# Other times for the wkv units, the rows and the choice of rows, four units of batch 1 in attention, scores turned by TensorE, and down products with h's low part last

### What does this kernel compute?

```python
x = x + attention(layernorm(x))          # linear attention with relu(q), relu(k), 32 wide heads
# wkv over time, for each channel; k = layernorm(x), v = ctx
def step(carry, kv_t):
    p, q, o = carry
    no = max(o, u + kt); A = exp(o - no); E = exp(u + kt - no)
    y = (A * p + E * vt) / (A * q + E)
    no2 = max(w + o, kt); A2 = exp(w + o - no2); E2 = exp(kt - no2)
    return (A2 * p + E2 * vt, A2 * q + E2, no2), y
x = x + wkv(w, u, layernorm(x), ctx)
# FFN on chosen tokens only
xn = layernorm(x)
scores = xn @ w_r + b_r
idx = top_k(scores, 512)
h = gelu(xn[idx] @ w1 + b1)              # 1024 -> 4096
x = x + zeros.at[idx].set(h @ w2 + b2)   # 4096 -> 1024
```

### Which lines change?

SIDE_UNITS is 20: attention carries the first four units of batch 1 besides the 16 of batch 0, with a unit at every 11 ticks where it was 14, and the steps of a unit stand closer together. In the FFN stage batch 1's units begin with the fifth. The leads are 22, 27 and 27 places where they were 13, 15 and 17, the norm of every batch stands six places ahead of its FFN, and the gather stands six places ahead of its statistics where it was four. The scores are no longer stored and loaded by DMA as a broadcast: TensorE turns each of the eight score columns, broadcast along the free axis, and ScalarE copies the result from PSUM. From the third on, the loads of y's rows are issued by ScalarE behind the stores of rows. In the first half of a chunk's down products, all but the last chunk, the passes with h's high part of all four tiles go first and those with the low part last.

```diff
+SIDE_UNITS = UNITS + 4
 CH = 8
 FPC = 4
 PLACES = 16
-LEADS = (0, 13, 15, 17)
+LEADS = (0, 22, 27, 27)
...
-        UNIT_AT = [TICKS + 4 + 14 * U for U in range(UNITS)]
-        ROW_AT = [UNIT_AT[15] + 22 + 5 * t for t in range(TT)]
+        UNIT_AT = [TICKS + 4 + 11 * U for U in range(SIDE_UNITS)]
+        ROW_AT = [UNIT_AT[SIDE_UNITS - 1] + 20 + 5 * t for t in range(TT)]
...
             def side(tick):
-                for U in range(UNITS):
-                    row, cols = U // 2 * P, slice(U % 2 * HALF, U % 2 * HALF + HALF)
-                    if tick == (UNIT_AT[0] - 2 if U == 0 else UNIT_AT[U - 1] + 5):
+                for U in range(SIDE_UNITS):
+                    row, cols = (U // 16 * KT + U % 16 // 2) * P, slice(U % 2 * HALF, U % 2 * HALF + HALF)
+                    if tick == (UNIT_AT[0] - 2 if U == 0 else UNIT_AT[U - 1] + 4):
+                        if U == 16:
+                            sp.wait_ge(kt_stored, 16 * 16)
                         if U:
                             sp.wait_ge(relus, 2 * U)
                             sp.wait_ge(own_set, U)
@@ -319,14 +322,14 @@
                             sp.wait_ge(kt_stored, 8 * 16)
                             sp.wait_ge(w_lo_ready, 16)
                         sp.dma_start(k, kT_dram[row:row + P, cols]).then_inc(k_in, 16)
-                    if tick == (UNIT_AT[0] - 2 if U == 0 else UNIT_AT[U - 1] + 11):
+                    if tick == (UNIT_AT[0] - 2 if U == 0 else UNIT_AT[U - 1] + 8):
...
             def unit(U, r):
-                column = U // 2
+                column = U % 16 // 2
                 if r == 0:
                     dve.wait_ge(k_in, 16 * U + 16)
                     dve.wait_ge(top_carried, U + 1)
@@ -526,7 +529,6 @@
                 if r == 1:
                     dve.wait_ge(topped, U + 1)
                     dve.scalar_tensor_tensor(k, top[:, 0:HALF], w_col[:, column:column + 1], k, ALU.add, ALU.subtract).then_inc(gapped, 1)
...
-        score_stored, scores_in, ranked = m.common_sem("score_stored"), m.common_sem("scores_in"), m.common_sem("ranked")
+        scores_turned, scores_shared, ranked = m.sem("scores_turned"), m.sem("scores_shared"), m.common_sem("ranked")
...
-        FIRST = -LEADS[1] - 2
+        FIRST = -6
...
-            return wkv_at(a) + XN_AT if a else FIRST
+            return a * BATCH - 6
+
+        def first_unit(a):
+
+            return SIDE_UNITS - 16 if a == 1 else 0
 
         def unit_at(U):
             return 11 * U // 2
 
         def row_at(t):
-            return unit_at(15) + 18 + 9 * t // 4
+            return unit_at(15) + 21 + 9 * t // 4
 
         SCORE_AT = row_at(7) + 2
-        RANK_AT = SCORE_AT + 3
+        RANK_AT = SCORE_AT + 4
         ORDER_AT = RANK_AT + 5
-        GATHER_AT = ORDER_AT + 5
-        NORM_AT = GATHER_AT + 4
-        XN_AT = NORM_AT + 3
+        GATHER_AT = ORDER_AT + 6
+        NORM_AT = GATHER_AT + 6
...
-            def load_row_y(a, t):
-                if t == 0:
-                    sp.wait_ge(num_ready, 16 * (a + 1))
-                    for s in range(2):
-                        sp.wait_ge(y_stored[s], a * 8 * 16)
-                if t >= 2:
-                    sp.wait_ge(row_ready, a * 8 + t - 1)
-                sp.dma_start(row_y[t % 2], y_dram[a * T:(a + 1) * T, :].rearrange("(p t) c -> p t c", t=TT)[:, t, :]).then_inc(row_y_in[t % 2], 16)
-
-            def share_scores(a):
-                sp.wait_ge(score_step, 2 * (a + 1))
-                sp.dma_start(score_dram[a * T:(a + 1) * T].rearrange("(p t) -> p t", p=P), score[:]).then_inc(score_stored, 16)
-                sp.wait_ge(score_stored, 16 * (a + 1))
+            def load_first_row_y(a, t):
                 for s in range(2):
-                    sp.wait_ge(y_stored[s], a * 8 * 16)
-                sp.dma_start(all_scores, score_dram[a * T:(a + 1) * T].rearrange("(a n) -> a n", a=1).to_broadcast([P, T])).then_inc(scores_in, 16)
+                    sp.wait_ge(y_stored[s], (a * 8 - 2) * 16)
+                sp.wait_ge(num_ready, 16 * (a + 1))
+                sp.dma_start(row_y[t], y_dram[a * T:(a + 1) * T, :].rearrange("(p t) c -> p t c", t=TT)[:, t, :]).then_inc(row_y_in[t], 16)
...
-                load_k(16 + s)
-                load_v(16 + s)
+                load_k(SIDE_UNITS + s)
+                load_v(SIDE_UNITS + s)
...
-                    for U in range(14):
+                    for U in range(first_unit(a), 14):
                         if w == unit_at(U) + 5:
                             load_k(a * 16 + U + 2)
                         if w == unit_at(U + 1) + 6:
                             load_v(a * 16 + U + 2)
                     for t in range(TT):
-                        if w == (row_at(0) - 5 if t < 3 else row_at(0) - 1 if t == 3 else row_at(t - 4) + 2):
+                        if w == (row_at(0) - 6 if t < 3 else row_at(0) - 3 if t == 3 else row_at(t - 4) + 4):
                             load_row_x(a, t)
-                        if w == (row_at(0) - 1 if t < 2 else row_at(t - 2) + 1):
-                            load_row_y(a, t)
+                        if t < 2 and w == row_at(0) - 3:
+                            load_first_row_y(a, t)
                     if w == row_at(7) + 1 and a + 1 < B:
                         for s in range(2):
                             load_k(a * 16 + 16 + s)
                             load_v(a * 16 + 16 + s)
-                    if w == SCORE_AT + 1:
-                        share_scores(a)
...
             def store_row(a, t):
                 act.wait_ge(row_ready, a * TT + t + 1)
                 act.dma_start(out[a * T:(a + 1) * T, :].rearrange("(p t) c -> p t c", t=TT)[:, t, :], row_x[t % 4]).then_inc(row_stored[t % 4], 16)
+                if t + 2 < TT:
+                    act.dma_start(row_y[t % 2], y_dram[a * T:(a + 1) * T, :].rearrange("(p t) c -> p t c", t=TT)[:, t + 2, :]).then_inc(row_y_in[t % 2], 16)
+
+            def spread_scores(a, half):
+                act.wait_ge(scores_turned, a * 2 - 1 + half)
+                if half == 0:
+                    for s in range(2):
+                        act.wait_ge(y_stored[s], (a * 8 - 2) * 16)
+                act.activation(all_scores.rearrange("p (n t) -> p t n", t=TT)[:, half * 4:half * 4 + 4, :],
+                               hy_ps[:, 3, :].rearrange("p (t n) -> p t n", n=P), ACT.Copy).then_inc(scores_shared, 1)
...
+                    for half in range(2):
+                        if w == SCORE_AT + 2 + half:
+                            spread_scores(a, half)
...
-                if a:
-                    dve.wait_ge(score_stored, a * 16)
+                if a > 1:
+                    dve.wait_ge(scores_turned, (a - 1) * 2)
...
             def row_rank(a, t):
                 if t == 0:
-                    dve.wait_ge(scores_in, a * 16 + 16)
+                    dve.wait_ge(scores_shared, a * 2)
...
+            def down_high(number, t, tiles):
+
+                pe.wait_ge(down_in[0], (number + 1) * 16)
+                if number:
+                    pe.wait_ge(added, number * 8 + t - 3)
+                for f in tiles:
+                    pe.wait_ge(h_hi_ready, number * FPC + f + 1)
+                    cols = slice(f % 2 * HALF, f % 2 * HALF + HALF)
+                    for part in range(2):
+                        pe.matmul(o_ps[:, t, :], h_hi[:, f, t * P:(t + 1) * P], down_w[:, 0, f // 2, part, cols],
+                                  start=f == 0 and part == 0, stop=False)
+
+            def down_low(number, t):
+
+                pe.wait_ge(h_lo_ready, number * FPC + FPC)
+                for f in range(FPC):
+                    cols = slice(f % 2 * HALF, f % 2 * HALF + HALF)
+                    mm = pe.matmul(o_ps[:, t, :], h_lo[:, f, t * P:(t + 1) * P], down_w[:, 0, f // 2, 0, cols],
+                                   start=False, stop=f == FPC - 1)
+                mm.then_inc(down_done, 1)
+
             def turn_y(V):
-                if V % 16 == 0 and V:
+                if V in (SIDE_UNITS, 34, 50):
                     pe.wait_ge(xt_lo, V // 16 * ST)
+                if V in (32, 48):
+                    pe.wait_ge(scores_shared, V // 16 * 2 - 2)
                 pe.wait_ge(y_ready, V + 1)
-                if V:
+                if V > SIDE_UNITS:
                     pe.wait_ge(y_evac, V)
                 for t in range(HALF // P):
                     mm = pe.transpose(hy_ps[:, 3, t * P:(t + 1) * P], own_v[:, V % 2, t * P:(t + 1) * P], ident[:])
                 mm.then_inc(y_turned, 1)
+
+            def turn_scores(a, half):
+                pe.wait_ge(score_step, 2 * (a + 1))
+                if half == 0:
+                    pe.wait_ge(y_evac, 16 * (a + 1))
+                else:
+                    pe.wait_ge(scores_shared, a * 2 - 1)
+                for t in range(4):
+                    mm = pe.transpose(hy_ps[:, 3, t * P:(t + 1) * P], score[:, half * 4 + t:half * 4 + t + 1].to_broadcast([P, P]), ident[:])
```

(86 more changed lines are left out.)

13 lines of the change are left out of this document (5 added, 8 removed).

### What did one profiled run look like?

The page is one execution under the profiler, slowest core; times in us unless marked ns, Lnnn a source line. Parts: engine busy times, 40 slices in busy tenths (PEclk is TensorE's granted clock), DMA queues, the critical chain, the costliest instruction groups (busy, mean ns, idle before and its releaser), DMA issues. The chain is left out here.

```text
span 3258.8 us, 43077 instructions
## 1 busy us (share of the span) xinstructions
PE 3127.5 (96%) x17152; PEld 2716.6 (83%) x17152; DVE 1902.3 (58%) x3022; ACT 974.0 (30%) x1718; POOL 427.9 (13%) x253
## 2 busy tenths in 40 slices
PE   7999999999999999999996999899998999999998
PEld 7998789988899887998785887778876888778887
DVE  5336564477844678535857776587757875631111
ACT  3322123322233222321114552245413553011110
POOL 2432222100221102221030000100001000110000
PEclk9999999999999999999997999999998999999999
DMA  7766657665576555677547667666695766755552
GB/s 282 282 247 244 220 197 271 243 229 181 171 280 260 212 209 162 244 284 282 194 149 259 242 239 300 244 242 230 226 350 180 264 250 241 286 225 207 194 194 103
DMA packets 222998, 759.05 MB, mean 233 GB/s; under 512 B 18128, under 2 KB 116688, under 8 KB 171216
## 3 DMA queue, kind: packets, MB, share of 16 engines
q1 hardware_dynamic: 146640, 693.36, 57.3%
q10 hardware_dynamic: 70528, 46.15, 4.4%
q0 software_dynamic: 5632, 16.80, 1.3%
HBM read 580.05 MB, written 188.78 MB: 236 GB/s over the span
## 5 line engine op out<-in xcount | busy, mean ns | idle before, releaser
L58 PE MATMUL att_ps<-att_w,att_act_hi 128*128 128x256 f32 x2048 | 584.8, 286 | 0.0
L59 PE MATMUL att_ps<-att_w,att_act_hi 128*128 128x256 f32 x2048 | 579.7, 283 | 0.0
L60 PE MATMUL att_ps<-att_w,att_act_lo 128*128 128x256 f32 x2048 | 579.2, 283 | 0.0
L58 PE MATMUL mix_o_ps<-mix_down_w,mix_h_hi 128*128 128x512 f32 x1024 | 410.0, 400 | 39.5 <-issue 21.1
L58 PE MATMUL att_ps<-att_act_hi,att_w 128*128 128x512 f32 x1024 | 406.0, 397 | 15.5 <-POOL att_act_lo L733 6.2
L58 PE MATMUL mix_hy_ps<-mix_xT_hi,mix_up_w 128*128 128x512 f32 x1024 | 403.9, 394 | 8.4 <-DVE mix_xT_lo L1709 8.4
L60 PE MATMUL mix_o_ps<-mix_down_w,mix_h_lo 128*128 128x512 f32 x1024 | 405.0, 395 | 0.0
L59 PE MATMUL mix_o_ps<-mix_down_w,mix_h_hi 128*128 128x512 f32 x1024 | 404.7, 395 | 0.0
L60 PE MATMUL att_ps<-att_act_hi,att_w 128*128 128x512 f32 x1024 | 401.6, 392 | 0.0
L60 PE MATMUL mix_hy_ps<-mix_xT_hi,mix_up_w 128*128 128x512 f32 x1024 | 401.2, 392 | 0.0
L59 PE MATMUL mix_hy_ps<-mix_xT_lo,mix_up_w 128*128 128x512 f32 x1024 | 401.0, 392 | 0.0
(11 more groups left out here) (210 smaller groups left out, 4937.7 us busy)
## 6 DMA issues: line engine op xcount, KB each, us to landing
mix_up_w<-w_split SPq DMA_DIRECT2D x128, 1024.0 KB, 5.0
mix_down_w<-w_split SPq DMA_DIRECT2D x64, 2048.0 KB, 7.7
att_w<-w_att SPq DMA_DIRECT2D x52, 2048.0 KB, 8.4
w_split<-attk_stage_pair SPq DMA_DIRECT2D x64, 1024.0 KB, 4.3
attk_stage_raw<-w_ffn SPq DMA_DIRECT2D x64, 512.0 KB, 8.8
w_att<-att_w SPq DMA_DIRECT2D x12, 2048.0 KB, 12.2
att_x_tok<-x SPq DMA_DIRECT2D x36, 512.0 KB, 4.7
both_x<-w_kvqp SPq DMA_DIRECT2D x16, 1024.0 KB, 8.3
```

The lines of the kernel that those rows point to most:

```text
L58: pe.matmul(out, w_hi, x_hi, start=start, stop=False)
L59: pe.matmul(out, w_hi, x_lo, start=False, stop=False)
L60: return pe.matmul(out, w_lo, x_hi, start=False, stop=stop)
```

### How long did it take before?

| | |
|---|---|
| time, median of 3 runs | 3265.43 us (3261.57 to 3265.87) |
| the profiled execution | 3260.93 us, span 3258.8 us |
| mean granted TensorE clock | 0.982 |
| TensorE busy | 3127.5 us, 96% |
| TensorE's weight loads busy | 2716.6 us, 83% |
| VectorE busy | 1902.3 us, 58% |
| ScalarE busy | 974.0 us, 30% |
| GpSimd busy | 427.9 us, 13% |
| DMA | 759.05 MB, mean 233 GB/s |

### What happened to the run time?

Faster: a run takes 1.8% less time than it did.

The changed kernel takes 3205.97 us (median of 4 runs, 3201.65 to 3209.04) against 3265.65 us before beside it; the ratio is 0.9819 (95% interval 0.9805 to 0.9833), 59.7 us faster. The profiled execution has a span of 3201.4 us and a mean granted clock of 0.992 (before 3258.8 us and 0.982).

A forecast was written before the change was run, and what follows sets the result against it. TensorE, busy for 96% of the span, was taken to bound the kernel. 43 us of waits plus 8 us of clock, less 8 us for score transposes and attention, made 43 us saved: 3222 us, range 3203 to 3248.

The forecast's parts named there:

- TensorE's "issue" waits: FFN stage: VectorE's additions come late behind statistics waiting for gathered rows; 15 of the 21.1 us expected to go.
- the prediction's strongest counter-case: TensorE's turns of scores and y wait for late VectorE, attention's units delay act_lo: 55 us cost, 3277 us; slower 0.04.
- The down products, 14 us forecast: FFN down products: low-part passes behind all four tiles' high parts give VectorE places; 14 of 18.4 us waits go.
- The clock, 8 us forecast: At four boundaries: the low clock after idle time costs about 3 us each; 8 us counted back.
- Attention, 5 us of new waits forecast: Attention: 20 units in the room of 16, each about 10 us of VectorE, cost 5 us of new waits.
- the 7.3 us wait of the first turn of y: FFN stage: first units start at place 0 instead of delaying norms and first up products; all 7.3 us go.

The follow-up runs named there:

- the run with the short chain: Changed kernel with only the order issued three places later and the gather two, nine places from order to statistics instead of 12: 3218.31 us, ratio 0.9856.

### Why was the prediction right in its total and wrong in two of its terms?

**What bounds the kernel, and the main cause.** 3222 us were forecast, 3203 to 3248, and 3206.0 measured: inside, and near the lower end. It was read that TensorE bounds the kernel and that only its idle time and the low clock after it can be won. That held: the last FFN, which has no other batch's work beside it, takes 349.4 us before and after, and the other three became 67.8 us shorter, 45.5 us of it idle time. The main cause of the measured 59.7 us is the new places: with the four units moved to attention the kernel took 3262.4 us, and with the new places of units, rows, ranking, gather and norm besides 3203.4 us, 59 us less, with nothing else changed. The tail of that chain is the larger part as far as one run can say: with ranking, order, gather, statistics and norm alone at their old places, and the units at the new ones, the changed kernel went from 3206.0 to 3245.3 us, 39 us of the 59. The places of units, rows and scores were not tried alone.

**How the places do it.** The prediction read TensorE's "issue" waits as additions of VectorE that stand behind statistics, which wait for the gathered rows. For the longest one this is shown. At the end of FFN 0 in the kernel before, from the timeline:

```profile
2074.33 1.05 POOL L1405 DMA_INDIRECT order<-mix_tok_i,mix_rank_i  x1 [22.43 <-DVE mix_rank_i L1687]
...
2083.97 1.67 POOL L1405 DMA_INDIRECT order<-mix_tok_i,mix_rank_i  x1 [0.31 <-issue]
...
2092.22 0.98 POOL L1414 DMA_INDIRECT both_x<-out,both_mine  x1 [6.58 <-DMA both_mine<-order]
...
2103.88 4.85 DVE L1693 BATCH_NORM_STATS2 mix_stats<-both_x 128x6 f32<-128x512 f32 x8 [9.32 <-DMA both_x<-out,both_mine]
...
2113.03 1.28 DVE L1638 TENSOR_TENSOR mix_acc<-mix_o_ps,mix_acc 128x512 f32<-128x512 f32 x2
2113.78 0.29 PEld L58 LDWEIGHTS mix_o_ps<-mix_down_w,mix_h_hi 128*128 128x128 f32 x1 [10.89 <-issue]
2113.81 0.76 PE L58 MATMUL mix_o_ps<-mix_down_w,mix_h_hi 128*128 128x512 f32 x1 [10.50 <-issue]
```

GpSimd's first store of the order was issued at 2074.3 us and the rows were there at 2103.9: 29.5 us for the chain (eight stores of the order, one load of the list, four gathers), where the nine places between order and statistics give about 24.6, an estimate by 2.73 us for a place (349.4 us over 128). VectorE stood 9.3 us, then had statistics and parts of a unit of wkv to do, and only then added the PSUM tile that TensorE wanted. In the changed kernel twelve places lie between order and statistics, and the wait in front of the same statistics is 1.9 us. The other long waits of TensorE before show VectorE late at other pieces too. TensorE waited 7.0 us for a low part of h at 2498.7 us, behind the statistics of batch 2, which had stood 6.5 us. It waited 3.0 us as "issue" at 2449.8 for an addition behind the ranking, which had stood 5.8 us for the scores, and 4.0 us at 2789 for one behind a row that had stood 4.4 us for y. So 10.5 of the 21.1 us of "issue" are shown to have the cause that was named, and 7.0 had another. All of these waits are gone or under 2 us in the changed kernel. The Trainium skill, page "DVE: scalar operands, raw-bit mode, write accounting and state across instructions", section 5, says that VectorE's queue is one in-order queue; the rows above agree, an addition whose operands were ready stood behind a statistic whose rows were not.

**What the wait's length did not decide.** With only the order and the gather issued later, VectorE waited 31.5 us for gathered rows, more than the 22.9 us before, and the kernel lost 12.3 us, not 60. What a wait costs depends on what stands behind it. In that run VectorE stood 13.0 us at batch 2's statistics and 13.2 us at batch 3's, both eight places ahead of their norm. The first made the FFN beside it 10.5 us longer (374.3 against 363.8 us): a unit of the next batch stood behind it in VectorE's order, and TensorE waited 5.4 us for it at a turn of y; in all its idle time there rose by 7.0 us and its busy time by 3.5. The second cost its FFN nothing (360.0 against 361.4 us), as no next batch is beside it. With all the old places of the tail, 11.8 us in front of statistics that stand three places ahead of a norm, which itself stands four places ahead of the FFN, made TensorE idle for 14.6 us before a down product and then for 8.4 us before a turn of y. That TensorE's turns of y would wait for a late VectorE was the prediction's strongest counter-case; in the changed kernel those for the unit's product are 1.2 us, and 9.0 us with the gather and the statistics put back to 7 and 3 places ahead of the norm. The pieces overlap: the late gather and statistics alone cost 11.4 us, batches 2 and 3 led by 22 places and not 27 alone 5.9 (the intervals of the two ratios overlap), the short way from the order to the statistics alone 12.3, and all the old places of the tail together 39.

**The down products, 14 us forecast, none found.** This is the step that failed. It was argued that TensorE's 18.4 us of waits for h's low part would mostly go when the passes with that part stand last. Alone in the kernel before the new order measured 3269.4 us (ratio 1.0009, 1.0000 to 1.0019): the waits for the low part fell from 18.4 to 11.6 us, and the "issue" waits before the down products rose from 21.1 to 30.6. TensorE waited there for VectorE as a whole, and the new order only changed at which of VectorE's products it met that: the 7.0 us behind batch 2's statistics became 8.5 us at the same piece. It also opens the fourth PSUM tile two places earlier, and so wants the additions of the chunk before it earlier; that this is what costs is argued, not shown. In the changed kernel the order put back gave 3198.6 us, 7 us faster than with it; the intervals of the two ratios just overlap, so a cost of the new order is likely, and no run shows a gain. The waits for the low part did fall to 0.6 us in the changed kernel, but by the places: with the old order of the down products they are 0.5 us as well. So the waits of this term went, but not by the step that was to take them away: that its 14 us are in the measured total is luck.

**The clock, 8 us forecast, about 22 found.** The other wrong term, and the largest miss in size: 8 us were counted back, from four boundaries with 3 us each. The low clock came with most of the stalls in the three FFNs, the ones behind rows and ranking too: before, ten stretches of the three FFNs between 1756 and 2880 us have a granted clock of about 0.50 (1.2 GHz), each with a stall of TensorE of 2.1 to 10.5 us in it or shortly ahead of it; after, the granted clock from 1753 to 3190 us is 1.00. TensorE's busy time in the three FFNs fell by 22.3 us (1107.5 to 1085.2) for nearly the same products. In the trace of before a pass of 512 columns starts 0.425 us after the one ahead of it at 1.2 GHz (2114.4 to 2116.1 us) and 0.226 us at 2.4 GHz (443 passes in the 100 us from 2900). After the 10.5 us of idle time the stretch from 2107.9 to 2118.1 us has a granted clock of 0.50, with 4.3 us of products in it. The Trainium skill, page "TensorE: Matmul & The Clock Gate", part 1, puts a cold pass of 512 columns at 426.7 ns and a warm one at 215.7; the trace agrees on the first, and is 10 ns above the second.

**Attention, 5 us of new waits forecast.** The first up product starts 10.2 us later (1737.8 to 1748.0 us), 13.3 us later with the four units alone. Over that stretch TensorE's waits for att_x_tok (the addition of the attention's output to x, which frees TensorE's PSUM banks) rose from 2.2 to 10.4 us and those for act_lo (the low part of the operands) from 21.1 to 23.7: VectorE has 47 us more to do there. All idle time of TensorE in the stretch rose by 7.0 us (66.4 to 73.4), and its busy time by 3.2. The forecast had the sign; its 5 us are half of what the stage became longer. In return FFN 0 lost the 7.3 us wait of the first turn of y and the low clock after it, and with the four units alone the kernel took 3262.4 us (ratio 0.9987): 4.1 us less on balance.

**The sum.** One change after the other, from the kernel before beside these runs (3266.5 us) to the changed one: four units -4.1 us, places -59.1, scores by TensorE and rows' loads by ScalarE -4.8 (within its uncertainty), order of the down products +7.4, together -60.6. It must come out so, as each step starts where the one before it ends; against the kernel timed beside the changed one it is 59.7. The forecast of 43 was 43 us of idle time and 8 of clock, less 8. The idle time came near (45.5 us found in the FFNs and 2.8 at the first norm), 14 of the clock's 22 us were missing, and a third of the idle time was booked on a part of the change that brings nothing. The missing clock is most of the 17 us by which the total was short.

### What carries over to other kernels?

Where engines run fixed orders side by side, measure the chain of DMAs between two pieces of one engine's order in units of that order (here 29.5 us against nine places of 2.73) and look at what stands behind the waiting piece that the bounding engine needs. The chain is not of one length: 29.5 to 31.7 us before, 34.9 to 40.2 us in the run with the short chain, from the first store to the statistics. Of two waits of 13 us, each eight places ahead of its norm, the one with nothing behind it but the own batch's work cost nothing, and the one with the next batch's units behind it cost 10.5 us. A wait of the bounding engine for a late engine's product is not taken away by asking for that product later, if the late engine is late as a whole. Look at what that engine waited for. Count the busy time of the same products before and after, since the low clock after a stall was here a third of the gain.

### What did the runs show of the hardware that was not expected?

The stalls of TensorE cost half as much again in clock here: over the three FFNs 45.5 us of idle time went, and 22.3 us of busy time with it. The turn of eight score columns by TensorE and the copies by ScalarE in place of two DMAs took VectorE's wait before the ranking from 13.4 us over the batches to 5.4, and the whole kernel from 3203.4 to 3198.6 us, a difference within the noise: with the ranking at its new place the wait for the scores cost little, if anything.
